# Pair products of 24 fields on one core: one field's load split into parts of 124 and four partitions

## The edit

Field 15's load, one transfer of 128 partitions with 8 KB each, becomes two, one of partitions 0 to 123 and one of partitions 124 to 127. Four DMA engines share the parts, where a whole load is spread over all 16. Each part adds 16 to the field's semaphore, so whoever waits for the field now waits for 32. Place, page and order of the load in ScalarE's program stay as they were.

```diff
 RESTED = 6
 SINGLE_AT_END = 6
+
+PARTED = 15
+PART = 124
...
     def loaded(self, f, nth):
 
-        return 16 * (nth - (f == self.rows[0][0]))
+        return 16 * (nth - (f == self.rows[0][0]) + (f == PARTED))
...
                     act.wait_ge(piece_done, HALVES * plan.load_freed[f, nth])
-                act.dma_start(page[k], x[f]).then_inc(x_loaded[f], 16)
+                for rows in (slice(0, PART), slice(PART, P)) if f == PARTED else (slice(0, P),):
+                    act.dma_start(page[k][rows], x[f, rows]).then_inc(x_loaded[f], 16)
```

## The computation

```python
# r_x: (2048, 24, 128) float32, W: (276, 128, 128) float32
def reference(r_x, W):
    pairs = np.array(list(itertools.combinations(range(24), 2)), dtype=np.int32)
    pi, pj = (pairs[:, 0], pairs[:, 1])
    xi = r_x[:, pi, :]
    xj = r_x[:, pj, :]
    return jnp.einsum('bpe,pef->bpf', xi, W) * xj      # (2048, 276, 128)
```

## The kernel as it stood

| | before |
|---|---|
| time of the profiled execution | 816.59 us |
| span of the core | 814.7 us |
| PE busy | 768.9 us (94%) |
| DVE busy | 687.6 us (84%) |
| ACT, POOL busy | 163.2 us, 266.3 us |
| DMA traffic | 337.46 MB, mean 414 GB/s |
| queue of SyncE (q1), queue of ScalarE (q10) | 87.0% and 12.3% of the 16 DMA engines' time |
| granted TensorE clock, mean | 0.987 of full speed |

### One profiled run, no edit

How to read it: one execution, slowest core, us unless ns; L and a number is a source line. 1 busy time by engine, 2 the same in 40 slices (tenths; PEclk the granted TensorE clock), 3 DMA queues, 4 the chain that set the end, 5 groups by cost and what they waited for, 6 DMA issues and landing times.

```text
span 814.7 us, 9242 instructions
## 1 busy us (share of the span) xinstructions
PE 768.9 (94%) x3312; PEld 624.3 (77%) x3312; DVE 687.6 (84%) x587; ACT 163.2 (20%) x409; POOL 266.3 (33%) x379
## 2 busy tenths in 40 slices
PE   6999999999999989979989898999999999999994
PEld 4888888888888768767777676778888888888883
DVE  3999999899998868868777786899999999999894
ACT  5322222212221111202211222131221212212200
POOL 6643333323332231313313332342332333223310
PEclk9999999999999989999999999999999999999998
DMA  8999999999999999999999999999999999999997
GB/s 344 427 430 426 426 430 428 428 429 425 427 429 426 431 426 426 430 426 416 407 402 401 406 401 366 393 387 409 411 429 426 418 425 429 415 425 432 427 421 309
DMA packets 37773, 337.46 MB, mean 414 GB/s; under 512 B 4192, under 2 KB 4192, under 8 KB 14048
## 3 DMA queue, kind: packets, MB, share of 16 engines
q1 hardware_dynamic: 25488, 299.64, 87.0%
q10 hardware_dynamic: 12240, 37.23, 12.3%
HBM read 47.45 MB, written 289.41 MB: 413 GB/s over the span
## 4 chain that ended last, share of the span: by engine, by line
PE 59%; DMA 31%; DVE 6%; issue 1%; POOL 1%; ACT 0%; DVEq 0%
DMA out_dram<-pages 31%; PE prod_ps L287 20%; PE prod_ps L288 20%; PE prod_ps L289 20%; DVE pages L384 5%; DMA pages<-x_dram 0%; DVE x_lo L359 0%; POOL x_lo L251 0%; POOL w_lo L243 0%; DVE pages L389 0%; ACT x_hi L328 0%; DVEq L161 0%
## 5 line engine op out<-in xcount | busy, mean ns | idle before, releaser
L384 DVE TENSOR_TENSOR pages<-prod_ps,pages 128x1024 f32<-128x1024 f32 x550 | 646.5, 1217 | 88.7 <-DMA out_dram<-pages 64.5
L287 PE MATMUL prod_ps<-x_hi,w_hi 128*128 128x512 f32 x1104 | 436.5, 395 | 34.2 <-DVE pages L384 20.0
L288 PE MATMUL prod_ps<-x_lo,w_hi 128*128 128x512 f32 x1104 | 433.4, 393 | 0.0
L289 PE MATMUL prod_ps<-x_hi,w_lo 128*128 128x512 f32 x1104 | 433.2, 392 | 0.0
L243 POOL TENSOR_TENSOR w_lo<-w_sb,w_hi 128x128 fp32r<-128x128 f32 x276 | 131.7, 478 | 492.7 <-ACT w_hi L315 492.7
L287 PEld LDWEIGHTS prod_ps<-x_hi,w_hi 128*128 128x128 f32 x1104 | 209.3, 190 | 92.0 <-issue 32.4
L289 PEld LDWEIGHTS prod_ps<-x_hi,w_lo 128*128 128x128 f32 x1104 | 209.3, 190 | 44.5
L288 PEld LDWEIGHTS prod_ps<-x_lo,w_hi 128*128 128x128 f32 x1104 | 209.6, 190 | 41.9
L315 ACT CAST w_hi<-w_sb 128x128 fp32r<-128x128 f32 x276 | 82.2, 299 | 598.2 <-PE prod_ps L289 596.2
L251 POOL TENSOR_TENSOR x_lo<-pages,x_hi 128x512 fp32r<-128x512 f32 x99 | 136.0, 1376 | 31.2 <-ACT x_hi L328 28.0
L328 ACT CAST x_hi<-pages 128x512 fp32r<-128x512 f32 x132 | 81.8, 622 | 27.6 <-PE prod_ps L289 14.0
## 6 DMA issues: line engine op xcount, KB each, us to landing
out_dram<-pages SPq DMA_DIRECT2D x117, 2048.0 KB, 18.9
out_dram<-pages SPq DMA_DIRECT2D x41, 1024.0 KB, 12.1
pages<-x_dram ACTq DMA_DIRECT2D x19, 1024.0 KB, 11.8
w_sb<-w_dram ACTq DMA_DIRECT2D x66, 256.0 KB, 9.8
pages<-x_dram SPq DMA_DIRECT2D x8, 1024.0 KB, 15.2
pages<-x_dram SPq DMA_DIRECT2D x4, 256.0 KB, 4.0
out_dram<-pages SPq DMA_DIRECT2D x4, 256.0 KB, 9.4
w_sb<-w_dram SPq DMA_DIRECT2D x3, 256.0 KB, 5.4
```

Of the source, the lines that this page charges most:

```text
L287: nc.tensor.matmul(prods[:, cols(b)], hi[:], x_hi[g % X_SLOTS][:], start=True, stop=False)
L288: nc.tensor.matmul(prods[:, cols(b)], hi[:], x_lo[g % X_SLOTS][:], start=False, stop=False)
L289: nc.tensor.matmul(prods[:, cols(b)], lo[:], x_hi[g % X_SLOTS][:], start=False, stop=True).then_inc(prod_ready, 1)
L384: nc.vector.tensor_tensor(page[k][:, half], prod_ps[q % 2][:, half], src[:, half], ALU.mult).then_inc(piece_done, 1)
```

## On the chip

The kernel now needs 0.52% more time.

The changed kernel took 821.09 us (median of five runs, 819.89 to 821.83) against 816.8 us for the kernel before: a ratio of 1.0052, 95% interval 1.0038 to 1.0067, so about 4.3 us slower.

The account below looks back on a forecast made before the run. The prediction took TensorE to bound the kernel until about 225 us, the stores until about 530 us, then TensorE again. It summed 816.9 + 7.2 (uneven bytes) + 1 (backlog or clock) = 825 us, between 818 and 834 us.

Parts of the forecast that it names:

- the load gets slow: Field 15's load, issued at 172.9 us beside the stores: 30 to 45 us for 31 rows, TensorE standing still 12 to 22 us.
- the uneven bytes add 7.2 us to the end: Store-held stretch, to about 530 us: four engines with 0.19 MB more each end every store later, TensorE behind it; 7.2 us.
- the pause would mostly vanish, at 1 us: TensorE's standstill near 194 us: mostly regained while stores set the pace; 1 us for a dry backlog or a falling clock.
- The prediction's way to no slowdown: Before 530 us stores catch up, by faster four engines or bytes fitting gaps: 817 us; chance of within 0.2%: 0.13.

## Afterwards

### Why the prediction was right in direction and wrong in its main cause

**The main cause of the 4.3 us is the pause that the late load makes; the uneven bytes by themselves measured 0.2 us, and 2.1 us at most.** The field's load, in parts on four DMA engines, is there 32.8 us after its issue; ScalarE waits 18.9 us for it, TensorE with it, no piece is finished and no store issued from 188.9 to 211.7 us. Twelve of the 16 DMA engines had finished the last store between 201.5 and 206.6 us and ran empty: 264 GB/s from 200 to 220 us, against 426 GB/s in the kernel before. Loading the field whole, over all 16 engines, but so late that ScalarE waited 21.0 us, cost even more than the change (821.96 us against 816.33 us, ratio 1.0062, 1.0047 to 1.0077), while the same load with a wait of 15.7 us cost 0.13% (-0.01% to 0.27%) and with 11.0 us nothing (815.92 us). A straight line between the waits of 15.7 and 21.0 us gives, as an estimate, 0.13% + 3.2/5.3 x 0.49% = 0.43% for 18.9 us, or 3.5 us of the 4.3; the rest is within the intervals, and the uneven bytes may have a part in it. The changed kernel's trace alone could not tell the two apart, as its four late engines hardly ran out of stores: the extra rows held these back by about as much as the other twelve stood empty. The kernels that have only one of the two decide it.

**That the load gets slow, with 31 rows on an engine in place of eight, and stops TensorE: right.** The forecast was 30 to 45 us for the load and 12 to 22 us of standstill; it was 32.8 us, and ScalarE stood still for 18.9 us, TensorE for 15.9 us in one piece. The trace shows why: on the four engines the field's rows of 8 KB ran from 177.7 to 205.8 us, 32 rows each and so 0.88 us to a row, which is about one row (0.31 us) and one row of 16 KB of a store (0.61 us) by turns. The Trainium skill (DMA: Bandwidth & Descriptors, "Queues, rings and completion order") has an engine take turns between its queues; the trace agrees, but where the page has it change after a whole packet, of some 9 to 17 descriptors, it changes here after every single row: most of an engine's load rows start 0.91 us after the one before. The same page ("Why a DMA increments its semaphore by 16 and not by 1") has a transfer use the largest number of engines up to 16 that divides its partitions, which is four for 124 and four for 4; the trace agrees, with four of a store's 16 completions 10.3 to 11.5 us late.

**That the uneven bytes add 7.2 us to the end, as four engines have 0.19 MB more each and every store ends with the slowest: wrong, and it was the largest term of the sum.** With field 0 in the same two parts, loaded so early that nothing waited for it, the kernel took 816.92 us against 816.69 us, ratio 1.0003 (0.9981 to 1.0026): the term measured 0.2 us, between -1.6 and +2.1 us, though one of the four executions took 3 us more. The step that failed was to take a mean DMA share of 1.01 for 16 engines equally loaded, so that any extra work on four would end last. In the kernel before one engine is behind by 12.4 us by 357 us, with the next at 3.8 us, so that four others can be later by several us in the stretch that the stores set. That the slow engine hides the 7 us is argued from these lags; that they cost 2.1 us at most is measured. The room is finite: with two fields in parts, 14.4 us more work on four engines, the kernel took 828.66 us, 12 us more.

**That the pause would mostly vanish, at 1 us, while a backlog keeps the four engines fed: wrongly sized, it is about 3.5 us.** The reasoning holds up to a point: TensorE has slack while stores set the pace, and a wait of 11.0 us is free. The four engines did stay fed, or nearly so. What the step left out is the other twelve, which had less to do and were without a store for 5 to 10 us. All 16 together had moved 4.62 MB less by 260 us in the changed kernel, 10.8 us of traffic at 428 GB/s, and 2.64 MB came back between 360 and 540 us, where the kernel before runs at 409, 407 and 378 GB/s and the changed one at 427, 422 and 389. The prediction's way to no slowdown was that the stores catch up before 530 us, the four engines being faster or the extra bytes fitting into gaps. Stores do catch up, by 2.64 MB, but it is the pause's loss that they make good; the rows of the four engines took 0.309 us, as the rows of loads over 16 engines did beside full queues, so no engine was faster.

**The number.** The forecast was 825 us (818 to 834) and the time 821.09 us: the slowdown was 4.3 us where 8.2 were forecast. That the time lies in the range is luck in part: a term of 7.2 us that measured 0.2 us and one of 1 us that is about 3.5 us stood in the same sum.

What stays open is why the rates after 360 us are higher after a pause. The runs agree that it goes with the slow engine being level again: it was 11.5 us late (mean of the stores from 360 to 380 us) in the kernel before, 4.8 us in the changed kernel, and 7.6 us in the kernel with the wait of 11.0 us, which won back 1.62 MB where the changed one won 2.64 MB. The rows of field loads tell where the kernel before loses the time: from 360 to 420 us 77 of its 383 took longer than 0.33 us, mean 0.378 us, with a mean DMA share of 1.00, where 2 of 268 did in the changed kernel, mean 0.311 us. A share counts such slow rows as busy. That they are slow since the other engines have no store left beside them, waiting for the slow one, is a reading, and no run changed the lag alone.

### What to carry to other kernels

The load on four DMA engines beside full store queues took 32.8 us here, where loads over sixteen took 11.8 us, so what to check first is the lead of its first use and of whatever stands behind it on the same queue, and only then its bytes. A standstill of ScalarE cost nothing here up to 11.0 us and 0.13% at 15.7 us, and from there to 21.0 us each further us cost 0.8 to 0.9 us. What covers it is the backlog, which can be read from the time between a store's issue and its first completion (13 to 16 us in front of these pauses), and what the stores can win back later (up to 2.64 MB here). A mean DMA share of 1 says nothing of the single engine: the spread of one store's 16 completions shows which of them sets the pace and how much room the others have.

### What the runs showed of the hardware

- One DMA engine runs some 3 to 4% slower than the others in the kernel before: its completions trail by 3.5 us at 130 us and by 12.4 us at 357 us. The instruction queue (q8) moved 27 packets of 0.44 MB for 0.2% of 16 engines' span, some 26 us of a single engine; 12 of the packets, 11 us of them, came before 357 us, so if all of that ran on one engine it would be nearly enough for the lag. The records don't name engines, so this is open.
- A pause long enough to empty the queues puts all 16 engines level: the last completion of a store came 11.5 us after the first in front of the pause and 0.4 us after it behind the pause. Where ScalarE's wait was only 11.0 us, two engines were still 3.7 and 4.2 us late afterwards, their queues not having run dry.
- After its standstill TensorE ran at the lower level of its clock, 1.2 GHz and not 2.4: the mean granted clock was 0.60 from 200 to 220 us, and matmuls from 211.8 to 215.7 us came 0.43 us apart in the chain, where they came 0.23 us apart before. This alone costs nothing that shows, as the kernel with a wait of 11.0 us had a mean of 0.81 in that stretch and took 815.92 us.
